# Unsplit f32 matmuls in place of three split ones in the down phase of a conditioned top-k expert layer

**Profiler page.** How to read it: one execution, slowest core, us unless ns; L and a number is a source line. 1 busy time by engine, 2 the same in 40 slices (tenths; PEclk the granted TensorE clock), 3 DMA queues, 4 the chain that set the end, 5 groups by cost and what they waited for, 6 DMA issues and landing times.

```text
span 1441.0 us, 25015 instructions
## 1 busy us (share of the span) xinstructions
PE 1403.1 (97%) x9960; PEld 1149.0 (80%) x9960; DVE 896.1 (62%) x1468; ACT 495.8 (34%) x705; POOL 75.7 (5%) x134
## 2 busy tenths in 40 slices
PE   6899999999999999999999889999999999999998
PEld 5688888888888878888887768888888888888887
DVE  4694662843825627538357777777777777777773
ACT  5454426335344263353454322222222222222220
POOL 1210201102002011020000000000000000000000
PEclk9999999999999999999999989999999999999999
DMA  7215225133342153341427856666656666666651
GB/s 244 79 44 183 82 102 188 63 109 127 117 157 81 58 173 121 115 137 44 162 96 242 290 176 226 226 219 221 215 209 232 213 225 231 221 227 220 212 203 59
DMA packets 157522, 235.99 MB, mean 164 GB/s; under 512 B 9950, under 2 KB 120414, under 8 KB 155870
## 3 DMA queue, kind: packets, MB, share of 16 engines
q1 hardware_dynamic: 153246, 232.36, 46.6%
q0 software_dynamic: 3840, 1.97, 0.5%
q10 hardware_dynamic: 320, 0.07, 0.0%
HBM read 156.76 MB, written 77.59 MB: 163 GB/s over the span
## 4 chain that ended last, share of the span: by engine, by line
PE 91%; DVE 4%; DMA 1%; issue 1%; ACT 1%; SPq 1%; DVEq 0%; ACTq 0%
PE chain_a L1179 24%; PE bank_a L1142 23%; PE bank_bc L1142 16%; PE chain_c L1179 12%; PE chain_b L1179 6%; PE bank_bc L1080 5%; PE bank_bc L1094 3%; PE bank_bc L1095 2%; DMA w_f<-bt_dram 1%; DVE w L787 1%; DMA w_f<-w_dram 1%; DVE slot L812 1%; PE bank_bc L1056 0%; DVE w_f L767 0%; PE bank_bc L1102 0%
## 5 line engine op out<-in xcount | busy, mean ns | idle before, releaser
L1179 PE MATMUL chain_a<-w,op 128*128 128x512 f32 x1536 | 366.1, 391 | 8.2 <-issue 8.2
L1142 PE MATMUL bank_a<-slot,w 128*128 128x512 f32 x1536 | 367.5, 393 | 0.2
L1179 PEld LDWEIGHTS chain_a<-w,op 128*128 128x128 f32 x1536 | 289.7, 189 | 69.0 <-issue 8.6
L1142 PEld LDWEIGHTS bank_a<-slot,w 128*128 128x128 f32 x1536 | 287.1, 189 | 63.5 <-DVE slot L812 3.2
L1142 PE MATMUL bank_bc<-slot,w 128*128 128x512 f32 x1152 | 274.4, 395 | 7.5 <-DVE rows L757 4.7
L1142 PEld LDWEIGHTS bank_bc<-slot,w 128*128 128x128 f32 x1152 | 217.6, 190 | 54.0 <-DVE rows L757 5.1
L1179 PE MATMUL chain_c<-w,op 128*128 128x512 f32 x768 | 184.5, 389 | 0.0
L1179 PEld LDWEIGHTS chain_c<-w,op 128*128 128x128 f32 x768 | 144.1, 188 | 29.9
L913 DVE TENSOR_TENSOR io<-chain_a,io 128x512 f32<-128x512 f32 x128 | 88.3, 690 | 125.4 <-PE chain_a L1179 123.4
L662 ACT ACTIVATE op<-p 128x512 fp32r<-128x512 f32 x96 | 57.1, 627 | 302.9 <-DVE p L876 238.2
L662 ACT ACTIVATE op<-s 128x512 fp32r<-128x512 f32 x128 | 80.6, 632 | 151.5 <-PE chain_a L1179 74.8
(11 more groups left out here) (78 smaller groups left out, 1078.6 us busy)
## 6 DMA issues: line engine op xcount, KB each, us to landing
x_in<-in_x SPq DMA_DIRECT2D x64, 512.0 KB, 4.1
p<-h_dram SPq DMA_DIRECT2D x32, 1024.0 KB, 7.7
gt<-g_dram SPq DMA_DIRECT2D x256, 128.0 KB
io<-in_x SPq DMA_DIRECT2D x32, 1024.0 KB, 5.2
out<-io SPq DMA_DIRECT2D x32, 1024.0 KB, 3.9
h_dram<-out_t SPq DMA_DIRECT2D x96, 256.0 KB, 2.1
h_dram<-out_u SPq DMA_DIRECT2D x8, 1024.0 KB, 4.9
w_f<-in_L_ffn_A SPq DMA_DIRECT2D x8, 512.0 KB, 8.2
```

Of the source, the lines that this page charges most:

```text
L1142: last = nc.tensor.matmul(up_bank(j, m), w7[j][:, a, c, m * P:(m + 1) * P], o[:, b, c % 2, :], start=(first and c == 0 and i == 0), stop=( ...
L1179: last = nc.tensor.matmul(chain_of(q, j), o[:, a, kt, :], w[:, b, kt, :], start=(first and kt == 0 and i == 0), stop=(kt == HK - 1 and i = ...
```

**Timings so far.**

| what | before |
|---|---|
| time, median of 3 runs | 1443.8 us (1443.5 to 1446.53) |
| the profiled execution: time / span | 1442.69 / 1441.0 us |
| PE (TensorE matmul) busy | 1403.1 us, 97% |
| DVE (VectorE) busy | 896.1 us, 62% |
| ACT (ScalarE) busy | 495.8 us, 34% |
| HBM traffic | 163 GB/s over the span |
| mean granted TensorE clock | 0.991 of full speed |
| up phase / down phase | to about 816 us / from there to the end |

**Reference program.**

```python
W = weights[condition]
y = jnp.einsum('bct,bcd->bdt', x, W)              # the conditioning: 64x64 by 64x1024 for each item
xf = y.reshape(-1, 1024)                          # 8192 rows
scores = xf @ Wr.T                                # router, 64 experts
top_vals, top_idx = jax.lax.top_k(scores, 16)
gates = jax.nn.softmax(top_vals, axis=-1)         # scattered into G, 8192 x 64
h = jnp.einsum('nd,krd->nkr', xf, A)              # up: 1024 -> 64 * 16
out = jnp.einsum('nkr,kdr->nd', h * G[:, :, None], B)   # down: 64 * 16 -> 1024
x + out * 2.0
```

**Patch.** The down phase multiplies the f32 operands as they are: one matmul for each group of three. The splits of p and of its sums (`operand_hi`, `operand_lo`) and of B (`weights_hi`, `weights_lo` of phase 1) are gone, and so are the eight operand buffers; there are three buffers for p instead of two, and two for its sums instead of one. VectorE's sums for the next pair are spread between its additions.

```diff
-            op_03 = [sb(d_ctx, f"op{i}", [P, 2, HK, P], F32R) for i in (0, 1, 2, 3)]
-            op_67 = [sb(d_ctx, f"op{i}", [P, 2, HK, P], F32R) for i in (6, 7)]
+            s32_1 = sb(d_ctx, "s32_1", [P, 4, HK, P])
+            p32_2 = sb(d_ctx, "p32_2", [P, MC, 2 * P])
...
-            op_45 = [sb(d_ctx, f"op{i}", [P, 2, HK, P], F32R) for i in (4, 5)]
...
-            s32 = sb(d_ctx, "s32", [P, 4, HK, P])
+            s32_0 = sb(d_ctx, "s32_0", [P, 4, HK, P])
...
             def load_p(q):
...
-                else:
-                    sp.wait_ge(d_lod, PROD * (q - 1))
+                elif q == 2:
+                    sp.wait_ge(m_ps, HK * UPRODS)
+                else:
+                    sp.wait_ge(d_ps, PROD * (q - 2))
...
-            for q in range(1, PAIRS):
-                for j in range(PROD):
-                    operand_hi(q, j)
...
             for q in range(PAIRS):
                 more = q + 1 < PAIRS
                 add(q, 0)
-                if q == 0:
-                    operand_lo(0, 5)
-                    operand_lo(0, 6)
-                    weights_lo(1, 6)
                 if more:
                     gate(q + 1)
-                    combine(q + 1, S1)
-                    combine(q + 1, S2)
                 add(q, 1)
                 if more:
-                    operand_lo(q + 1, 0)
-                    operand_lo(q + 1, 1)
+                    combine(q + 1, S1)
                 add(q, 2)
                 if more:
-                    operand_lo(q + 1, 2)
-                    combine(q + 1, S3)
+                    combine(q + 1, S2)
...
             def product(q, j):
-                n = PROD * q + j
                 if q == 0:
-                    pe.wait_ge(w_lod, PROD + j + 1)
+                    pe.wait_ge(w_in[j], 16)
...
-                pe.wait_ge(d_lod, n + 1)
+                if j == 0:
+                    pe.wait_ge(gated, q + 1)
+                if j in D_STEP:
+                    pe.wait_ge(d_made, 4 * q + D_STEP[j])
                 first = j in (0, 1, 3)
-                o, w = op[n % SLOTS], w7[j][:, :, :, :]
+                o = p_block(q, j)
                 for kt in range(HK):
-                    for i, (a, b) in enumerate(((1, 0), (0, 1), (0, 0))):
-                        last = nc.tensor.matmul(chain_of(q, j), o[:, a, kt, :], w[:, b, kt, :],
-                                                start=(first and kt == 0 and i == 0),
-                                                stop=(kt == HK - 1 and i == 2), skip_group_check=not first)
+                    last = nc.tensor.matmul(chain_of(q, j), o[:, kt, :], w_f32[j][:, 1, kt, :],
+                                            start=(first and kt == 0), stop=(kt == HK - 1), skip_group_check=not first)
                 last.then_inc(d_ps, 1)
```

More of the change, by code:

```diff
@@ L44, in conditioned_moe_kernel @@
     STEPS8 = 8
-    SLOTS = 8
+    PS = 3
     IOS = 3
@@ L105, in conditioned_moe_kernel @@
         with ExitStack() as d_ctx:
-            op_03 = [sb(d_ctx, f"op{i}", [P, 2, HK, P], F32R) for i in (0, 1, 2, 3)]
-            op_67 = [sb(d_ctx, f"op{i}", [P, 2, HK, P], F32R) for i in (6, 7)]
+            s32_1 = sb(d_ctx, "s32_1", [P, 4, HK, P])
+            p32_2 = sb(d_ctx, "p32_2", [P, MC, 2 * P])
+            sb(d_ctx, "spare_2", [P, MC, 2 * P])
             io_1 = sb(d_ctx, "io_1", [P, 2, D])
@@ L111, in conditioned_moe_kernel @@
             p32_1 = sb(d_ctx, "p32_1", [P, MC, 2 * P])
-            op_45 = [sb(d_ctx, f"op{i}", [P, 2, HK, P], F32R) for i in (4, 5)]
+            sb(d_ctx, "spare_b22", [P, MC, 2 * P])
             gt_0 = sb(d_ctx, "gt_0", [P, MC, 2 * P])
@@ L120, in conditioned_moe_kernel @@
             chain_b = d_ctx.enter_context(nc.psum_tensor("chain_b", [P, 2, BANK], F32))
-        op = op_03 + op_45 + op_67
         io = [io_0, io_1, io_2]
-        p32 = [p32_0, p32_1]
+        p32 = [p32_0, p32_1, p32_2]
+        s32 = [s32_0, s32_1]
         gt = [gt_0, gt_1]
@@ L179, in conditioned_moe_kernel @@
         w_in = [sem(f"w_in{j}") for j in range(PROD)]
-        p_in = [sem(f"p_in{i}") for i in range(2)]
+        p_in = [sem(f"p_in{i}") for i in range(PS)]
         gt_landed = [sem(f"gt_landed{i}") for i in range(2)]
@@ L183, in conditioned_moe_kernel @@
         d_made = sem("d_made")
-        d_hid = sem("d_hid")
-        d_lod = sem("d_lod")
         d_ps = sem("d_ps")
@@ L259, in p_half @@
         def p_half(q, tile, half):
-            return p32[q % 2][:, half * HK:(half + 1) * HK, tile * P:(tile + 1) * P]
+            return p32[q % PS][:, half * HK:(half + 1) * HK, tile * P:(tile + 1) * P]
         def p_block(q, j):
             if j in D_STEP:
-                return s32[:, D_STEP[j] - 1, :, :]
+                return s32[q % 2][:, D_STEP[j] - 1, :, :]
             return {A11: p_half(q, 0, 0), A12: p_half(q, 0, 1), A22: p_half(q, 1, 1)}[j]
@@ L402, in load_p @@
                         sp.wait_ge(ht_stored[m], 48 * (u + 1))
-                sp.dma_start(p32[q % 2][:, :, :], h_dram[g, :, :, half * 2 * P:(half + 1) * 2 * P]
-                             ).then_inc(p_in[q % 2], 16)
+                sp.dma_start(p32[q % PS][:, :, :], h_dram[g, :, :, half * 2 * P:(half + 1) * 2 * P]
+                             ).then_inc(p_in[q % PS], 16)
             def load_residual(q):
@@ L594, in scores_out, with weights_hi @@
                 nc.scalar.activation(sg0[:, :], bank_bc[:, 2 + gi, :], ACT.Copy).then_inc(s_out, 1)
[L596 to L602, removed]
-                    else:
-                        act.wait_ge(a_out[1], {B21: HK, B22: MC}[PW[j]])
-                    if j >= 3:
-                        act.wait_ge(a_ps, 2 * MC)
-                else:
-                    act.wait_ge(w_in[j], 16)
+            def weights_hi(j):
+                if PW[j] in A_MADE:
+                    act.wait_ge(a_made, A_MADE[PW[j]])
+                elif PW[j] == B11:
+                    act.wait_ge(a_out[0], HK)
+                else:
+                    act.wait_ge(a_out[1], {B21: HK, B22: MC}[PW[j]])
+                if j >= 3:
+                    act.wait_ge(a_ps, 2 * MC)
                 nc.scalar.activation(w7[j][:, 0, :, :], w_f32[j][:, 1, :, :], ACT.Copy).then_inc(w_hid, 1)
@@ L645, in gates_out @@
                 nc.scalar.activation(sg0[:, :], bank_bc[:, 3, :], ACT.Copy).then_inc(gt_out, 1)
-            def operand_hi(q, j):
-                n = PROD * q + j
[L650 to L662, removed]
             act.wait_ge(cond_in, 16)
@@ L674, in _ @@
                 a_evict(m)
-            weights_hi(0, 0)
+            weights_hi(0)
             batch(0, 3)
@@ L679, in _ @@
             batch(0, 4)
-            weights_hi(0, 1)
+            weights_hi(1)
             for q in range(UPAIRS):
@@ L686, in _ @@
                         for m in range(HK):
-                            if not more and j == 6 and m == 2:
-                                weights_hi(1, 5)
                             copy_out(p, m)
@@ L703, in _ @@
                     if q == 0 and j < 5:
-                        weights_hi(0, 2 + j)
+                        weights_hi(2 + j)
                     if j < 5:
@@ L780, in b_combine, with weights_lo @@
                 nc.vector.tensor_tensor(b_21, b_21, b_22, ALU.subtract).then_inc(bt_made, 1)
[L782 to L786, removed]
+            def weights_lo(j):
+                dve.wait_ge(w_hid, j + 1)
+                dve.wait_ge(a_made, {0: 1, 1: 3, 2: 3, 3: 3}.get(j, 4))
                 nc.vector.tensor_tensor(w7[j][:, 1, :, :], w_f32[j][:, 1, :, :],
@@ L874, in gate @@
                 dve.wait_ge(gt_landed[q % 2], 16 * MC * (q // 2 + 1))
-                dve.wait_ge(p_in[q % 2], 16 * (q // 2 + 1))
-                nc.vector.tensor_tensor(p32[q % 2][:, :, :], p32[q % 2][:, :, :], gt[q % 2][:, :, :],
+                dve.wait_ge(p_in[q % PS], 16 * (q // PS + 1))
+                nc.vector.tensor_tensor(p32[q % PS][:, :, :], p32[q % PS][:, :, :], gt[q % 2][:, :, :],
                                         ALU.mult).then_inc(gated, 1)
@@ L891, in combine @@
                             dve.wait_ge(bw_stored[i], 16 * HK)
+                    elif q == 1:
+                        dve.wait_ge(m_ps, HK * UPRODS)
                     else:
-                        dve.wait_ge(d_lod, PROD * q)
+                        dve.wait_ge(d_ps, PROD * (q - 1))
                 else:
@@ L897, in combine @@
                 nc.vector.tensor_tensor(p_block(q, j), a, b, how).then_inc(d_made, 1)
[L899 to L903, removed]
             def add(q, j):
@@ L925, in _ @@
             a_combine(T1)
-            weights_lo(0, 0)
+            weights_lo(0)
             batch_lo(0, 3)
@@ L930, in _ @@
             batch_lo(0, 4)
-            weights_lo(0, 1)
+            weights_lo(1)
             for q in range(UPAIRS):
@@ L940, in _ @@
                         if q == 0:
-                            weights_lo(0, 2)
+                            weights_lo(2)
```

(30 more changed lines are left out.)

**Estimate beforehand.** The prediction took TensorE to bound the down phase: 896 groups, each 200 ns longer, add 179 us, less some 4 us of idle time, giving 1619 us. The range was 1596 to 1634 us, with 0.91 for slower.

**Outcome.** New time over old: 1.0969, so slower.

The kernel after takes 1584.84 us (median; 1583.61 to 1585.34) where the kernel before took 1444.24 us: the ratio is 1.0969, with a 95% interval of 1.095 to 1.0988.

A forecast was written before the change was run, and what follows sets the result against it.

The forecast's parts named there:

- TensorE sets the time of the down phase: Down phase: TensorE is busy for all 100.00 of 100 us at the full clock, VectorE for 72, ScalarE for 23.
- the price of an unsplit f32 matmul: Down phase: 512 columns in f32 cost 880 ns against 680 for three split matmuls; +179 us over 896 groups.
- two cycles: Conditioning's 64x64x64 f32 matmuls: 68.8 ns an instruction less 13.4 leaves 55 ns for 64 columns, about two cycles per column.
- The other side: Down phase: f32 at one cycle per column plus an unhidden weight load, 453 ns a pair, near 1240 us; 0.08 for faster.
- the fixed part of an instruction: Down phase: 13.4 ns beyond the columns, from split matmuls, added to each of two f32 instructions: 2 x (426.7 + 13.4) = 880 ns.
- neither engine ends a wait here: Down phase: removing splits from ScalarE and VectorE pays almost nothing; some 4 us of TensorE's idle time might go.
- the low end of the range: Down phase, 1596 us: the 13.4 ns hidden, 853 ns for each f32 matmul, +155 us.

**Why the direction was right and the size wrong.**

The prediction was 1619 us, within 1596 to 1634; measured were 1584.84 us.

**TensorE sets the time of the down phase: right.** It was busy for 100.00 of 100 us before and after the change. Taking work off ScalarE and VectorE couldn't pay there: with the splits of p put back as work that nothing reads, VectorE was busy for 56 of 100 us instead of 38, and the kernel took 1584.1 us, where it took 1584.84 us without them.

**The main cause of the loss is the price of an unsplit f32 matmul.** The prediction read from the f32 matmuls of the conditioning (the 64x64 multiplication ahead of the up phase) that an f32 matmul runs as two instructions, each at two clock cycles a column. That is what happened: eight instructions in a block product of four matmuls, 429.2 ns each for 512 columns. A matmul costs 858 ns, while the three split ones cost 680 ns. Over the 896 groups of three split matmuls in the down phase (32 pairs of row tiles, 7 block products in a pair, 4 groups in each) a pair takes 24.03 instead of 19.04 us, and this is +159.7 us. With all splits put back beside the f32 matmuls, as work that nothing reads, the kernel has the other work and the waits of before; it took 1600.78 us against 1443.94 us, +156.8 us. (The longest wait is 2 us shorter in it, 6.21 instead of 8.21 us.) The Trainium skill, page "FP8 and Floating Point Precision", section "TensorE Precision Notes", counts four passes for true FP32; 858 ns is 4.02 times the 213.3 ns of 512 columns, which agrees.

**That two cycles came out of the reading was in part luck.** The prediction divided the 1.10 us of one conditioning call, 64 instructions, by 16 groups of four at work together, 68.8 ns each, and took off 13.4 ns, which left 55 ns for 64 columns. But by the start times in the same trace the groups follow each other every 58.3 ns inside the call: 53.3 ns for 64 columns at two cycles and 5.0 besides; the other 0.17 us lie at the call's ends. Taking off too much made up for counting the ends in. Read this way, the same row would have bounded the part beyond the columns at 5 ns, and an estimate from it, 2 x (426.7 + 5) = 863 ns, gives about 1604 us.

**The other side, one cycle a column and about 1240 us, is refuted.** It supposed that half of the time of the conditioning's instructions was a weight load that nothing hid. With f32 matmuls of 256 columns an instruction took 215.8 ns, with 512 columns 429.2 ns: the price is per column, at two cycles, and the weight load is hidden.

**The step that failed first is the fixed part of an instruction.** The prediction took the 13.4 ns that a split matmul takes beyond its columns and added them to each of the two f32 instructions (880 ns a matmul). An f32 instruction takes 2.5 ns beyond its columns: 858 ns a matmul. The forecast of 179 us for this term was 19.5 us too high. Halving the matmuls showed that, at the full clock, both parts are fixed: 120.0 ns for 256 split columns (13.3 beyond them), 215.8 ns for 256 unsplit ones (2.5 beyond). In these runs the fixed part goes with the type and not with the length, so it could not be carried from one to the other. Its origin isn't settled: with 96 instead of 128 weight columns a split matmul took 230 ns instead of 226.7, so it doesn't come from loading all 128.

**The second step that failed is "neither engine ends a wait here".** The prediction judged by a window in the middle of the phase and allowed some 4 us for idle time. The change gave 17.0 us back where the up phase and the down phase meet: the first down matmul came 8.2 us sooner, and the waits in the first pair nearly went. The seven splits of B stood on ScalarE's and VectorE's queues there. The last one took VectorE 2.29 us, after it had waited 4.45 us for a DMA and for ScalarE's copy, and held up the additions behind it, so that TensorE idled for 8.21 us and then ran a block product at a clock that had fallen to 0.50, in 4.7 us instead of 2.72. The chain of waits of the kernel before already passed through this DMA (7.51 us) and this split, outside the stretch that the prediction looked at. With both splits put back the kernel took 1600.78 us, with those of p alone 1584.1 us; so the splits of B cost 16.7 us, and the new buffers for p and its sums show no gain: with them, and with the splits of B, the waits of 2.78, 2.75 and 6.21 us were there.

**The sum.** 159.7 - 17.0 = 142.7 us, the growth of the span; the prediction had 179 - 4 = 175 us. By these terms either error alone would have left the time above 1596 us, the low end of the range (1599.5 us with the right price of a matmul, 1605.8 us with the right idle time); both went the same way. That low end was the case in which the fixed part is hidden, with hardly any idle time given back (its own terms add up to 1595 us); the range let the terms err one at a time.

**What to carry to other kernels.**

Price a matmul by type from rows of the same type: here an f32 one of 128x128 by 128x512 cost 858 ns and a float32r one 226.7 ns, so three split matmuls took less time than one unsplit, in a kernel whose TensorE is the bound and whose other engines have time for the splits. When work is taken off an engine that is idle in the middle of a phase, look also at the few us where phases meet: there one 2.3 us operation, which itself waited 4.5 us for its input, stood ahead of others in VectorE's queue and held TensorE for 8 us, and the clock fell besides. An order of VectorE's work that puts the additions ahead of that split would be the thing to try in the kernel before; it wasn't tried.

**What the runs showed of the hardware that was not expected.**

- The cost of a matmul beyond its columns depends on its type: 13.4 ns for float32r at 512 and 13.3 ns at 256 columns, 2.5 ns at both for an f32 instruction. This holds at the full clock. At the lower one, by the start times in the traces, float32r matmuls of 512 columns followed each other every 426.7 ns (one cycle of 1.2 GHz a column, in the kernel before after the wait of 8.21 us) and f32 instructions every 852 to 854 ns (two cycles a column, with all splits put back): nothing is left beyond the columns. Why is open.
- Fewer weight columns made a float32r matmul no faster but 3 ns slower: 230 ns with 96, 226.7 ns with 128, though the weight load itself took 161 instead of 188 ns. Why is open.
- While TensorE waited for 8.21 us at the start of the down phase, its granted clock fell to 0.50, the lower level, and the next block product took 4.7 us instead of 2.72. In the kernel after, which waited there for 1.44 us, it stayed at 1.00 (from 814 to 820 us).
